# Halving two neighbouring copied slots in one VectorE operation, with a copy ring of four slots held as two pairs

## The diff under test

VectorE halves two neighbouring copied slots in one operation. The ring of copied slots grows from three to four, held as two pairs, and a copy waits for the pair that was in its place. The folds take 8 and 6 slots in place of 7 and 7. The tiles of the routing are released with the first stage, which gives the larger tiles their room.

```diff
-        tmp2 = sb("tmp2", [P, NT, E], c=c12)
-        m1 = sb("m1", [P, NT, E], c=c12)
...
+        c1 = ExitStack()
+        tmp2 = sb("tmp2", [P, NT, E], c=c1)
+        m1 = sb("m1", [P, NT, E], c=c1)
...
-        HY = NY // 2
+        FOLDS = ((0, 8), (8, NY))
+        HY = 8
         RS = 3
-        NCP = 3
+        NCP = 4
...
                 def halve(n, y):
 
-                    dve.wait_ge(b_cp, n * NY + y + 1)
+                    dve.wait_ge(b_cp, n * NY + y + 2)
                     if n >= 1 and y % HY == 0:
                         dve.wait_ge(b_q, 3 * (2 * (n - 1) + y // HY) + 1)
-                    dve.tensor_tensor(half[:, y // HY, y % HY, :, :], cp[:, (n * NY + y) % NCP, :, 0:P // 2],
-                                      cp[:, (n * NY + y) % NCP, :, P // 2:], ALU.max).then_inc(b_h, 1)
+                    r = (n * NY + y) % NCP
+                    dve.tensor_tensor(half[:, y // HY, y % HY:y % HY + 2, :, :], cp[:, r:r + 2, :, 0:P // 2],
+                                      cp[:, r:r + 2, :, P // 2:], ALU.max).then_inc(b_h, 1)
...
                     if step == 0:
-                        dve.wait_ge(b_h, n * NY + (h + 1) * HY)
-                        dve.tensor_tensor(quarter[:, :, :, :], half[:, h, :, :, 0:P // 4], half[:, h, :, :, P // 4:],
+                        dve.wait_ge(b_h, (n * NY + y1) // 2)
+                        dve.tensor_tensor(quarter[:, 0:ny, :, :], half[:, h, 0:ny, :, 0:P // 4], half[:, h, 0:ny, :, P // 4:],
                                           ALU.max).then_inc(b_q, 1)
...
                     if j < 0:
                         halve(n, NY - 2)
-                        halve(n, NY - 1)
...
                             halve(n, 2 * j)
-                            halve(n, 2 * j + 1)
...
                     if y >= NCP:
-                        act.wait_ge(b_h, y - NCP + 1)
+                        act.wait_ge(b_h, (y - NCP) // 2 + 1)
```

More of the change, by code:

```diff
@@ L126, in moe_attention_kernel @@
         after_bf = sb("after_bf", [P, P], BF16, c=c12)
-        tmp2 = sb("tmp2", [P, NT, E], c=c12)
-        m1 = sb("m1", [P, NT, E], c=c12)
[L129 to L137, removed]
+        c1 = ExitStack()
+        tmp2 = sb("tmp2", [P, NT, E], c=c1)
+        m1 = sb("m1", [P, NT, E], c=c1)
+        m2 = sb("m2", [P, NT, E], c=c1)
+        assign = sb("assign", [P, NT, E], c=c1)
+        slotk = sb("slotk", [P, NT, E], c=c1)
+        w8 = sb("w8", [P, E], c=c1)
+        rsm = sb("rsm", [P, 8, NT], c=c1)
+        elig = sb("elig", [P, 2, NT], BF16, c=c1)
+        escan = sb("escan", [P, 2, NT], BF16, c=c1)
+        ones_nt = sb("ones_nt", [P, NT], c=c1)
+        ovf = sb("ovf", [P, NT], c=c1)
         mx, sm, p1, p2, fb, fbn, t1, t2 = (rsm[:, j, :] for j in range(8))
-        c1 = ExitStack()
         hfb = sb("hfb", [P, FC, T], c=c1)
@@ L974, in fold @@
                         dve.wait_ge(b_q, done)
+                    y0, y1 = FOLDS[h]
+                    ny = y1 - y0
                     if step == 0:
-                        dve.wait_ge(b_h, n * NY + (h + 1) * HY)
-                        dve.tensor_tensor(quarter[:, :, :, :], half[:, h, :, :, 0:P // 4], half[:, h, :, :, P // 4:],
+                        dve.wait_ge(b_h, (n * NY + y1) // 2)
+                        dve.tensor_tensor(quarter[:, 0:ny, :, :], half[:, h, 0:ny, :, 0:P // 4], half[:, h, 0:ny, :, P // 4:],
                                           ALU.max).then_inc(b_q, 1)
                     elif step == 1:
-                        dve.tensor_tensor(eighth[:, :, :, :], quarter[:, :, :, 0:P // 8], quarter[:, :, :, P // 8:],
+                        dve.tensor_tensor(eighth[:, 0:ny, :, :], quarter[:, 0:ny, :, 0:P // 8], quarter[:, 0:ny, :, P // 8:],
                                           ALU.max).then_inc(b_q, 1)
                     else:
-                        own = blkmax[:, n % 2, h * HY * 8:(h + 1) * HY * 8].rearrange("p (y b) -> p y b", b=8)
-                        dve.tensor_reduce(own, eighth[:, :, :, :], AX.X, ALU.max).then_inc(b_q, 1)
+                        own = blkmax[:, n % 2, y0 * 8:y1 * 8].rearrange("p (y b) -> p y b", b=8)
+                        dve.tensor_reduce(own, eighth[:, 0:ny, :, :], AX.X, ALU.max).then_inc(b_q, 1)
                 def row_maxima(n):
```

## The computation

```python
q = (x @ Wq.T + bq).reshape(B, T, H, D)
k = (x @ Wk.T + bk).reshape(B, T, H, D)
v = (x @ Wv.T + bv).reshape(B, T, H, D)
scores = jnp.einsum('bqhd,bkhd->bhqk', q, k) * attn_scale[0]
mask = _chunk_mask(T, CHUNK)
scores = jnp.where(mask[None, None], -jnp.inf, scores)
attn = jax.nn.softmax(scores, axis=-1)
out = jnp.einsum('bhqk,bkhd->bqhd', attn, v).reshape(B, T, C)
...
# experts: top 2 of 8 by softmax(xf @ Wr), capacity 320 each, a fallback MLP for overflow
h = jax.nn.gelu(xf[idx] @ W1[e] + b1[e], approximate=False)
y_e = h @ W2[e] + b2[e]
y = y.at[idx].add(y_e * (w_e[idx] * valid)[:, None])
...
x = x + attention(xn) + ffn(xn)
```

## The kernel as it stood

| what | value |
|---|---|
| time, median of 3 runs | 503.66 us (500.94 to 505.59) |
| time of the profiled execution | 500.97 us |
| span of the profiled execution | 499.1 us |
| mean granted TensorE clock | 0.928 of full |
| busy in the span: PE, DVE, ACT, POOL | 85%, 71%, 68%, 49% |
| copies of the maxima stage | from 89.4 us, the last starts at 285.7 us |

### One profiled run, no edit

The page is one execution under the profiler, slowest core; times in us unless marked ns, Lnnn a source line. Parts: engine busy times, 40 slices in busy tenths (PEclk is TensorE's granted clock), DMA queues, the critical chain, the costliest instruction groups (busy, mean ns, idle before and its releaser), DMA issues. The chain is left out here.

```text
span 499.1 us, 10164 instructions
## 1 busy us (share of the span) xinstructions
PE 425.9 (85%) x3350; PEld 223.4 (45%) x3350; DVE 354.9 (71%) x772; ACT 340.2 (68%) x406; POOL 246.3 (49%) x252
## 2 busy tenths in 40 slices
PE   2989598879797916799999939999999999999994
PEld 1566545344352503455565523444443434444442
DVE  5674875578797943978888845778777777677775
ACT  2465543767686723488887828887878887888780
POOL 6477000677777788800000037716547465665671
PEclk9989798988897965899999968999999999999998
DMA  6868467432488792225342001372747474756001
GB/s 189 307 217 263 113 201 246 122 96 77 73 164 146 148 154 51 70 77 148 114 113 78 16 22 37 78 165 46 170 107 153 100 153 95 147 111 128 24 2 42
DMA packets 45615, 59.41 MB, mean 119 GB/s; under 512 B 9530, under 2 KB 37644, under 8 KB 44412
## 3 DMA queue, kind: packets, MB, share of 16 engines
q1 hardware_dynamic: 40332, 56.08, 46.1%
q0 software_dynamic: 4096, 2.62, 2.6%
q10 hardware_dynamic: 1152, 0.26, 0.3%
HBM read 44.00 MB, written 20.71 MB: 130 GB/s over the span
## 5 line engine op out<-in xcount | busy, mean ns | idle before, releaser
L1425 ACT ACTIVATE pb<-ps 128x1024 f32<-128x1024 f32 x160 | 155.4, 1024 | 30.3 <-PE ps L1547 30.3
L1460 DVE TENSOR_TENSOR pb<-pb,keep_min 128x512 f32<-128x512 f32 (+1 forms) x160 | 105.3, 669 | 58.9 <-ACT pb L1425 58.4
L1091 ACT ACTIVATE cp<-pm 128x1024 bf16<-128x1024 f32 x112 | 110.9, 1022 | 45.1 <-PE pm L1153 39.6
L1547 PE MATMUL ps<-qT,kT 74*128 74x384 bf16 (+3 forms) x512 | 96.0, 308 | 3.7 <-ACTq L1415 2.1
L924 POOL DMA_INDIRECT xg_d<-xn_all,idx x64 | 65.8, 1028 | 60.4 <-issue 60.4
L958 DVE TENSOR_REDUCE blkmax<-pm 128x8 f32<-128x1024 f32 x48 | 58.7, 1222 | 44.9 <-PE pm L1153 44.6
L1565 PE MATMUL po<-pb,v_s 128*32 128x512 f32 (+3 forms) x1024 | 89.3, 445 | 0.7 <-DVE pb L1460 0.7
L1391 POOL DMA_INDIRECT g<-y_d,idx_s x64 | 70.5, 1102 | 23.9 <-issue 17.1
L1547 PEld LDWEIGHTS ps<-qT,kT 74*128 74x128 bf16 x512 | 37.8, 98 | 76.7 <-ACT pb L1425 47.5
L1144 PE MATMUL pm<-mk,mq 32*128 32x128 bf16 (+3 forms) x512 | 43.5, 315 | 19.3 <-DMA mk<-kp_d 9.1
L1153 PE MATMUL pm<-hide,ident_bf 128*128 128x256 bf16 (+1 forms) x320 | 48.5, 265 | 0.0
(11 more groups left out here) (142 smaller groups left out, 570.3 us busy)
## 6 DMA issues: line engine op xcount, KB each, us to landing
qT<-qp_d SPq DMA_DIRECT2D x24, 384.0 KB
kT<-kp_d SPq DMA_DIRECT2D x24, 384.0 KB
mq<-qp_d SPq DMA_DIRECT2D x64, 64.0 KB, 3.1
mk<-kp_d SPq DMA_DIRECT2D x64, 64.0 KB, 3.2
w_s<-in_L_ffn_W_dram SPq DMA_DIRECT2D x16, 256.0 KB, 3.2
qp_d<-parts SPq DMA_DIRECT2D x8, 384.0 KB, 2.8
kp_d<-parts SPq DMA_DIRECT2D x8, 384.0 KB, 3.4
xT<-xnT_d SPq DMA_DIRECT2D x12, 256.0 KB, 4.7
```

Of the source, the lines that this page charges most:

```text
L1091: act.activation(cp[:, y % NCP, :, :], pm[:, bank:bank + 2, :].rearrange("p a (b c) -> p (a b) c", c=P), ACT.Copy).then_inc(b_cp, 1)
L1425: act.activation(pb[:, r, :], ps[:, s:s + 2, :].rearrange("p a c -> p (a c)"), ACT.Exp).then_inc(a_e, 1)
L1460: dve.tensor_tensor(v, v, m, ALU.min).then_inc(a_m, 1)
L1547: mm = pe.matmul(o, kT[0:SROWS, k % 2, h, kt * P:(kt + 1) * P], qT[0:SROWS, k % 2, h, 0:nq], start=(c0 % 512 == 0), stop=True, skip_group_ ...
```

## Timing with the edit

Change in run time: +0.73%.

| what | before | changed |
|---|---|---|
| median of 20 runs each | 504.59 us (497.17 to 509.56) | 506.08 us (501.90 to 510.95) |
| profiled execution, its span | 500.97 us, 499.1 us | 503.25 us, 501.5 us |
| VectorE busy in the span | 354.9 us | 350.3 us |

The ratio of the changed kernel to the one before is 1.0073, 95% interval 1.0041 to 1.0104. It leaves out every execution over 1.5% above its own kernel's fastest one; that keeps 10 of 20 of before and 17 of 20 of the changed one, and over all 20 the medians differ by 1.49 us, which is 0.30%. So the change brought no gain. It came out slower by 0.3% by these medians and by 0.7% by the ratio, and the two ranges of single runs overlap almost whole.

The account below looks back on a forecast made before the run. No engine alone was taken to set the pace: PE, ScalarE and VectorE hand slots around, and the stall waits for transfers. Gains of 1.5 and 1 us, 2.5 us off 503.66, gave 501.0 us, range 497.0 to 504.5.

Parts of the forecast that it names:

- Saved VectorE time per pair: Halvings on VectorE: a merged pair takes about 0.68 us in place of 0.83, saving 0.15 us, 8 us over the stage.
- A quarter of what VectorE saves outside the stall passes to the path, 1.5 us: Where PE is nearly full, a quarter of the 6 us VectorE saves outside the stall shortens the time: 1.5 us.
- The copies' wait for halvings, 4.4 us, returns 1 us: Ring of copied slots: the looser ring removes copies' waits of 4.4 us in five places, of which 1 us counts.
- The stall of 174 to 191 us swallows what lies ahead of it: Around 174 to 191 us PE waits for transfers of mk and experts' rows, swallowing VectorE's savings in batches 2 and 3.
- The strongest way to the other side, a pair that starts late, 511 us: Pair waits for both copies: 0.25 us on 40 pairs, about 511 us; chance 0.06 for slower by over 1%.

## Review

### Why the prediction was wrong

The forecast was 501.0 us, a gain of 2.5 us. Measured were 506.08 us beside 504.59 us over all runs, ratio 1.0073 (1.0041 to 1.0104). **The main cause of the missing gain is that VectorE's halving is all but off the path of the dense stage: it holds one copy up by 0.19 us a batch, and the wider ring alone takes that away.** With the halvings cut from 45.5 to 18.2 us in all, 27.3 us less work, a batch in the dense stretch took 22.11 us; with a ring of four and the halvings left single it took 22.11 us as well, and in the kernel before 22.30 us. What merging spares, 4.8 us, VectorE spends idle, waiting for PE's next slot. Ahead of the stall no gain shows either: from the row maxima of batch 0 to those of batch 2 the cut halvings took 43.77 us, where five traces with full ones and the ring of three took 43.03 to 45.01 us.

- **Saved VectorE time per pair: mis-sized.** The prediction said 0.15 us a pair, 8 us in all. It took two durations of 416 ns as 0.83 us, but the second begins before the first has ended, and two in a row span 0.75 us in the timeline. A pair lasts 0.68 us, as forecast, which is 0.07 us less; over the whole stage the sums differ by 45.5 - 40.7 = 4.8 us, 0.085 us a pair. "Perfetto Trace Analysis" of the Trainium skill, in "Optimizing Scalar/DVE Operations", gives about 60 ns of busy time as VectorE's cost of an access to SBUF for each operation; the 0.07 us here are near it.
- **A quarter of what VectorE saves outside the stall passes to the path, 1.5 us: this step failed.** With the ring of four, merged and single halvings took the same 22.11 us a dense batch, so nothing of the merging passed there. PE's 19.55 busy of 20 us had been read rightly, and the share should have been zero. The same section of the Trainium skill says that larger operations help throughput "if the engine is saturated". By that rule the trace agrees: VectorE is busy 17.04 of 20 us there, less than PE.
- **The copies' wait for halvings, 4.4 us, returns 1 us: right in kind.** The wait went to zero, and the three last batches with the tail took 60.14 us before and 59.61 us after, 0.53 us less. All of this is the wider ring's: with the halvings left single it is 59.61 us too, and the two copies that took 2.13 us with a ring of three take 1.94 us.
- **The stall of 174 to 191 us swallows what lies ahead of it: not refuted, and not tested by itself.** The row maxima of batch 2 came at 166.85 us before and 167.29 us after, so nothing came early that the stall could have swallowed, and the experts' rows came 23.96 and 25.65 us after that. The operands of batch 4 are issued when TensorE has written the last slot of batch 2 (at 151.88 and 152.30 us), and the one that PE waits for came 32.1 and 33.6 us later. So a gain ahead of that slot would start the transfer earlier too, and whether it would all be lost is open.
- **Not in the prediction: VectorE is the last to be waited for just behind the stall.** There it has the halvings of batch 3's end, the folds and the experts' result `y_s` in one queue, and PE waited 2.24 us for `y_s` before and 2.37 us changed. From the experts' rows to the row maxima of batch 4 two pairs of single traces with the same granted clock from 204 to 224 us would give the ring of four about 1.07 us: 41.43 us with ring three and 40.36 us changed (0.83), 40.34 us before and 39.28 us with ring four and single halvings (0.91). But without the attention the stretch took 39.93 and 36.29 us with ring three and 39.94 us changed, and without the transfers of the attention's q and k as well 43.54 us with ring three and 42.41 and 42.09 us with ring four. So a gain by the wider ring is not shown here. That VectorE's queue can be worth time outside the dense batches is: with the halvings cut the whole kernel took 497.44 us beside 507.60 us of before (ratio 0.991, 0.985 to 0.997), and this stretch 35.03 us; but the cut takes 27.3 us from VectorE, nearly six times what merging does.
- **The strongest way to the other side, a pair that starts late, 511 us: not what happened.** The changed kernel is 1.49 us and not 7 us above the one before, and with single halvings, without attention and without the q and k transfers, the time was 298.19 us beside 297.33 us with pairs.
- **The range of 497.0 to 504.5 us was drawn around three runs.** Twenty runs of the unchanged kernel went from 497.17 to 509.56 us, and its median moved from the 503.66 us of those three to 504.59 us.

By the dense batches the edit should have won 0.53 us, and it did not win it. In the pair of traces, the changed one loses 1.69 us at the stall and 0.93 us in the attention. Both vary by more than that with no such edit: the way from the row maxima of batch 2 to the experts' rows took 23.56 us with ring four and single halvings, 23.14 us in the changed kernel without attention, and 24.94 us in the kernel before with its routing tiles given up early; the attention took 204.35 to 208.43 us with the same instructions, with the clock from 304 to 324 us between 1.00 and 0.74. This scatter is large enough for the measured difference, but that it is its cause is argued and not shown.

What stays open is a small cost of the edit itself. The changed kernel's median was above that of the kernel before, cut in the same way, in three comparisons: by 1.49 us whole, by 2.26 us without the attention (the means by 0.56 us), and by 1.60 us also without the q and k transfers. In each the runs of both overlap. If it is a cost, nothing points to the merging (single halvings were no faster, 298.19 beside 297.33 us) or to the placement of the tiles (299.33 beside 299.32 us). The ring of four and the folds of 8 and 6 slots were not tried alone. From the row maxima of batch 0 to those of batch 2 the traces with ring four show 45.00, 45.28, 44.96, 44.89 and 43.91 us, those with ring three 44.62, 44.58, 43.03, 44.57 and 45.01 us, which does not separate them.

### What to carry to other kernels

Before merging operations on an engine, take those operations away almost whole in one run: 27 us less on VectorE left the dense batches at 22.11 us, and that one run bounds every smaller saving there. Count two overlapping operations by the time from the first start to the last end, not by twice the duration. Where a change is worth less than 1% of a kernel whose runs scatter by 2.5%, compare the distances inside the traces, such as one batch's to the next, which repeated here within 0.06 us, and set the spread of all runs beside any ratio.

### What the runs showed of the hardware that was not expected

A VectorE operation can take much longer than its like while GpSimd works. The fold of 896 columns took 0.61 us in the dense stretch and 1.68 us at 201.79 us, when GpSimd was multiplying and adding tiles of 128x512 (from 197.91 to 203.0 us with short gaps); one halving of 512 columns took up to 1.49 us against a median of 0.416. "SBUF — State Buffer" of the Trainium skill tells in "SBUF: two separate sides" of a port pair that VectorE and GpSimd hold one at a time, for a whole instruction; the long ones lie where GpSimd is busy, so the traces agree, though no run here took GpSimd's work away.

The granted clock carries a short stall further than its length. It was 0.50, the lower level of 1.2 GHz, from 178 to 198 us of the kernel before, while PE stood for transfers (until 183.96 and again until 190.81 us) and for some us after, and 1.00 again from 202 us. After PE's wait of 2.24 us for `y_s`, a VectorE result, near 208 us its mean was 0.75 from 210 to 214 us, and 0.50 in the changed kernel after a wait of 2.37 us; in a kernel without the attention, where that wait was 1.44 us, it stayed at 1.00. The changed kernel, with the busy us of PE, PEld, DVE, ACT and POOL, then granted clock, DMA share and GB/s:

```profile
210.00:214.00 4.00, 3.96 (x17) 2.14 (x18) 3.03 (x4) 1.55 (x2) 3.57 (x3) 0.50 0.15 41
```

"TensorE: Matmul & The Clock Gate" of the Trainium skill describes in "HAM oscillation — how this bites in real kernels" that a wait for DMA between stretches of matmuls makes the next one start at the low clock. The stall's rows agree with it.
